# A four-layer graph network on one core: values stationary in the attention, three fp32r passes in the gates

### What does this kernel compute?

```python
# layer 1, after messages m were summed per node into agg
gi = agg @ W_ih.T + b_ih                  # 1024x512 by 512x1536
gh = h @ W_hh.T + b_hh                    # 1024x512 by 512x1536
r = sigmoid(i_r + h_r); z = sigmoid(i_z + h_z)
n = tanh(i_n + r * h_n)
h_new = (1.0 - z) * n + z * h
# layer 2: attention over edges, 8 heads of 64 features
q, k, v = split(x @ W)
aw = einsum('ehf,ehf->eh', q[src] * scaling, k[dest])
alpha = softmax of aw over the edges of one src
out = segment_sum(alpha[:, :, None] * v[dest], src)
```

### What does the change do?

In the attention the values become the stationary operand, in matmuls of 64 stationary columns; four units of a head are weighed together, into partitions 0 to 63 and 64 to 127 of one bank. The result is copied, turned back by TensorE and divided. The scores of unit u + 1 are issued in iteration u, and ScalarE's copies of unit u - 2 stand in front of the exponential of unit u. The results share three buffers instead of two and two. In the gates, all 24 products are three fp32r passes from block 1 on. For that the load of the counts moves behind the gates, the sums of the counts move to the last eight of 24 groups of projections, and the masks still wait for all eight sums. Several semaphores of the early planning are merged into two.

```diff
@@ sync: the counts are loaded later
-            sp.wait_ge(t_mm, 2 * NB)
-            sp.wait_ge(s_cnt, 16)
-            sp.dma_start(cnt, cnt_dram).then_inc(s_cback, 16)
...
             sp.wait_ge(gate_mm, NB)
+            sp.wait_ge(s_cnt, 16)
             sp.dma_start(wk_s, wqkv[:, D:2 * D].rearrange("(k p) n -> p k n", p=P)).then_inc(s_wkv, 16)
             sp.dma_start(wv_s, wqkv[:, 2 * D:3 * D].rearrange("(k p) n -> p k n", p=P)).then_inc(s_wkv, 16)
+            sp.dma_start(cnt, cnt_dram).then_inc(s_cback, 16)
@@ GpSimd, gates
                 pool.tensor_tensor(hx_lo[i % 2][:], xt[:, :, s], hx_hi[i % 2][:].bitcast(F32), ALU.subtract).then_inc(hx_split, 1)
+                if i:
+                    n = half_done(pool.tensor_copy(m_hi[i % 2][:], m_t[:, :, s]))
+                    pool.wait_ge(pool_half, n)
+                    pool.tensor_tensor(m_lo[:, :, s], m_t[:, :, s], m_hi[i % 2][:].bitcast(F32), ALU.subtract).then_inc(hx_split, 1)
@@ ScalarE, gates
+            for k, c in late_h:
+                act.activation(whh_hi[k, c][:], whh_s[:, k, c * D:(c + 1) * D], ACT.Copy).then_inc(whh_half_late, 1)
+            act.wait_ge(s_wih, 16)
+            act.wait_ge(s_wih_b, 16)
+            for k, c in late_i:
+                act.activation(wih_hi[k, c][:], (wih_a, wih_b)[k // 2][:, k % 2, c * D:(c + 1) * D], ACT.Copy)\
+                   .then_inc(whh_half_late, 1)
@@ ScalarE, projections
-                if g < NB:
+                if g >= 2 * NB:
+                    n = g - 2 * NB
                     act.wait_ge(s_cback, 16)
-                    if g:
-                        act.wait_ge(cn_out, g)
-                    act.activation(cnt_junk, cnt[:, g, :], ACT.Copy, accum_out=outdeg[:, g:g + 1]).then_inc(cn_out, 1)
+                    if n:
+                        act.wait_ge(cn_out, n)
+                    act.activation(cnt_junk, cnt[:, n, :], ACT.Copy, accum_out=outdeg[:, n:n + 1]).then_inc(cn_out, 1)
@@ ScalarE, attention
             def prob_out(u):
+                n, i = u // 4, u % 4
+                if n >= 2:
+                    act.wait_ge(s_pv, n - 1)
                 for c in range(2):
                     act.wait_ge(s_tr, 2 * u + c + 1)
-                    if u >= 2:
-                        act.wait_ge(s_pv, u - 1)
-                    act.activation(prob_t[:, u % 2, c * 512:(c + 1) * 512], ps[:, 4 + c, :], ACT.Copy)\
-                       .then_inc(s_tout, 1)
+                    act.activation(prob_t[n % 2][c][:, :, i * P:(i + 1) * P],
+                                   ps[:, 4 + c, :].rearrange("p (b n) -> p b n", n=P), ACT.Copy).then_inc(s_tout, 1)
+
+            def turned_out(n):
+                act.wait_ge(s_pv, n + 1)
+                if n >= 2:
+                    act.wait_ge(att_mm, n - 1)
+                act.activation(att_t[:, n % 2, :], ps[:, 6 + n % 2, 0:2 * P], ACT.Copy).then_inc(att_out, 1)
             U = H * NB
-            for u in range(U + 2):
+            act.wait_ge(s_qk[1], 64)
+            for u in range(U + 7):
+                if 2 <= u < U + 2:
+                    prob_out(u - 2)
                 if u < U:
                     exps(u)
-                if u >= 2:
-                    prob_out(u - 2)
+                if u >= 10 and u % 4 == 2:
+                    turned_out((u - 10) // 4)
@@ TensorE, gates
-                    if (k, c) in parts:
-                        three_passes(pe, bank, k, hx_hi[i % 2][:, k, :], hx_lo[i % 2][:, k, :], whh_hi[k, c][:], whh_lo[k, c][:],
-                                     start=start, stop=stop)
+                    if i or (k, c) in parts:
+                        mm = three_passes(pe, bank, k, hx_hi[i % 2][:, k, :], hx_lo[i % 2][:, k, :], whh_hi[k, c][:], whh_lo[k, c][:],
+                                          start=start, stop=stop)
...
+                    else:
+                        if i == 1:
+                            pe.wait_ge(whh_split_late, len(parts) - EARLY + len(late_h) + n + 1)
+                        mm = three_passes(pe, ps[:, q + c, :], k, m_hi[i % 2][:, k, :], m_lo[:, k, s], wih_hi[k, c][:],
+                                          wih_lo[k, c][:], start=(k == 2 and c == 2), stop=(k == 1))
@@ TensorE, attention
-            def weigh(u):
-                h, i = u // NB, u % NB
-                if i == 0 and h >= 2:
-                    pe.wait_ge(s_att, h - 1)
-                for b in range(NB):
-                    if b % 4 == 0:
-                        pe.wait_ge(s_tout, 2 * u + 1 + b // 4)
-                    mm = pe.matmul(ps[:, 6 + h % 2, i * DH:(i + 1) * DH], prob_t[:, u % 2, b * P:(b + 1) * P],
-                                   v_s[:, b, h * DH:(h + 1) * DH], start=(b == 0), stop=(b == NB - 1))
-                mm.then_inc(s_pv, 1)
+            def weigh(n, c):
+                h = n // 2
+                if c == 0 and n >= 2:
+                    pe.wait_ge(s_att, n - 1)
+                pe.wait_ge(s_tout, 8 * n + 7 + c)
+                for b in range(4):
+                    for a in range(2):
+                        mm = pe.matmul(ps[a * DH:(a + 1) * DH, 6 + n % 2, 0:2 * P], v_s[:, 4 * c + b, h * DH:(h + 1) * DH],
+                                       prob_t[n % 2][c][:, b, a * 2 * P:(a + 1) * 2 * P], start=(c == 0 and b == 0),
+                                       stop=(c == 1 and b == 3))
+                if c == 1:
+                    mm.then_inc(s_pv, 1)
+
+            def turn_back(n):
+                pe.wait_ge(att_out, n + 1)
+                for g in range(2):
+                    mm = pe.transpose(ps[:, 6 + n % 2, (2 + g) * P:(3 + g) * P], att_t[:, n % 2, g * P:(g + 1) * P], ident[:])
+                mm.then_inc(att_mm, 1)
             U = H * NB
-            for u in range(U + 3):
-                if u < U:
-                    scores(u)
+            scores(0)
+            for u in range(U + 8):
+                if u + 1 < U:
+                    scores(u + 1)
                 if 2 <= u < U + 2:
                     turn_probs(u - 2)
-                if u >= 3:
-                    weigh(u - 3)
+                if u >= 11 and u % 4 == 3:
+                    turn_back((u - 11) // 4)
+                if 6 <= u < U + 6 and u % 4 == 2:
+                    weigh((u - 6) // 4, 0)
+                if u >= 8 and u % 4 == 0:
+                    weigh((u - 8) // 4, 1)
@@ VectorE, gates
+            dve.wait_ge(gate_mm, 1)
+            for n, (k, c) in enumerate(late_i):
+                dve.wait_ge(whh_half_late, late + n + 1)
+                dve.tensor_tensor(wih_lo[k, c][:], (wih_a, wih_b)[k // 2][:, k % 2, c * D:(c + 1) * D],
+                                  wih_hi[k, c][:].bitcast(F32), ALU.subtract).then_inc(whh_split_late, 1)
@@ VectorE, attention
             def lowest(u):
 
                 dve.wait_ge(s_mm, u + 1)
-                if u >= 2:
-                    dve.wait_ge(s_prob, u - 1)
-                dve.tensor_tensor_reduce(out=logit[:, u % 2, :],
+                if u >= 3:
+                    dve.wait_ge(s_tr, 2 * u - 4)
+                dve.tensor_tensor_reduce(out=logit[u % 3],
...
-            def head_out(h):
-                dve.wait_ge(s_pv, NB * (h + 1))
-                c = slice(h * NB, (h + 1) * NB)
+            def nodes_out(n):
+                h, i = n // 2, n % 2 * 4
+                c = slice(4 * n, 4 * n + 4)
                 link(dve.tensor_scalar(rden[:, c], den[:, c], TINY, None, ALU.max))
                 link(dve.reciprocal(rden[:, c], rden[:, c]))
...
+                dve.wait_ge(att_mm, n + 1)
```

More of the change, by code:

```diff
@@ L142, in gnn_kernel @@
         EARLY = 4
-        whh_hi = {kc: fast(f"whh_hi_{n}", kb, [P, D]) for n, (kc, kb) in enumerate(zip(parts, (56, 58, 68, 70, 48, 50, 136)))}
-        whh_lo = {(k, c): fast(f"whh_lo_{k}_{c}", 138 + 6 * k + 2 * c, [P, D]) for k, c in parts}
+        late_h = ((2, 2), (3, 2), (3, 0), (3, 1), (2, 1))
+        late_i = tuple((k, c) for k in (2, 3, 0, 1) for c in range(3))
+        whh_hi = {kc: fast(f"whh_hi_{n}", kb, [P, D]) for n, (kc, kb) in
+                  enumerate(zip(parts + late_h, (56, 58, 68, 70, 48, 50, 136, 0, 2, 4, 6, 8)))}
+        whh_lo = {(k, c): fast(f"whh_lo_{k}_{c}", 138 + 6 * k + 2 * c, [P, D]) for k, c in parts + late_h}
+        wih_hi = {kc: fast(f"wih_hi_{n}", kb, [P, D]) for n, (kc, kb) in enumerate(zip(late_i, (*range(10, 32, 2), 120)))}
+        wih_lo = {(k, c): fast(f"wih_lo_{k}_{c}", (174 if k < 2 else 108) + 6 * (k % 2) + 2 * c, [P, D]) for k, c in late_i}
         hx_hi, hx_lo = ([fast(f"hx_{n}_{u}", kb, [P, KD, P]) for u, kb in enumerate(kbs)] for n, kbs in
@@ L150, in gnn_kernel @@
         agg_hi, agg_lo = fast("agg_hi", 120, [P, KD, N]), fast("agg_lo", 174, [P, KD, N])
-        m_t = rows(92, KD, N)
+        m_t, m_lo = rows(92, KD, N), fast("m_lo", 92, [P, KD, N])
+        m_hi = [fast(f"m_hi_{u}", 122 + 2 * u, [P, KD, P]) for u in range(2)]
         indeg_all = at(162, 4)
-        rz_s = rows(120, 2, 2 * D)
-        n_s = rows(128, 2, D)
```

(154 more changed lines are left out.)

### Where does the old version spend its time?

The page is one execution under the profiler, slowest core; times in us unless marked ns, Lnnn a source line. Parts: engine busy times, 40 slices in busy tenths (PEclk is TensorE's granted clock), DMA queues, the critical chain, the costliest instruction groups (busy, mean ns, idle before and its releaser), DMA issues.

```text
span 1157.8 us, 18292 instructions
## 1 busy us (share of the span) xinstructions
PE 1032.8 (89%) x5067; PEld 785.5 (68%) x5068; DVE 768.0 (66%) x1408; ACT 602.8 (52%) x931; POOL 364.5 (31%) x375
## 2 busy tenths in 40 slices
PE   6575994799999999997999999599899999996997
PEld 2233772577777777775855555378699999996786
DVE  5684952699898988986534454653376666666665
ACT  2345530799898889885111222262355555554330
POOL 1332103577777777773220100200030000003060
PEclk9676897899999999998899999899999999998899
DMA  7002416888888888883620000236522222202101
GB/s 254 1 1 83 183 74 224 255 259 261 259 261 261 257 262 262 259 263 113 269 91 1 1 1 0 73 127 201 145 56 55 56 56 56 55 1 107 40 19 55
DMA packets 62582, 152.18 MB, mean 131 GB/s; under 512 B 8240, under 2 KB 25392, under 8 KB 62256
## 3 DMA queue, kind: packets, MB, share of 16 engines
q1 hardware_dynamic: 41392, 82.08, 22.0%
q0 software_dynamic: 21120, 69.22, 19.1%
HBM read 130.30 MB, written 20.97 MB: 131 GB/s over the span
## 4 chain that ended last, share of the span: by engine, by line
PE 62%; POOL 15%; DVE 9%; issue 8%; ACT 2%; DMA 2%; SPq 1%; DVEq 0%; ACTq 0%
POOL arena L512 15%; PE ps L1031 9%; PE ps L963 7%; PE ps L324 5%; PE ps L326 5%; PE ps L325 5%; PE ps L1010 5%; PE ps L1019 5%; PE ps L884 4%; PE ps L785 3%; PE ps L957 3%; PE ps L899 3%; DVE arena L1225 3%; DMA arena<-in_attr_t_dram 1%; PE ps L1083 1%
## 5 line engine op out<-in xcount | busy, mean ns | idle before, releaser
L512 POOL DMA_INDIRECT arena<-messages_dram,src_i x264 | 253.6, 961 | 147.6 <-issue 137.3
L1351 DVE SCALAR_TENSOR_TENSOR msg_lo<-ps,msg_hi 128x1024 fp32r<-128x1024 f32 x132 | 161.5, 1224 | 9.2 <-ACT msg_hi L670 2.8
L661 ACT ACTIVATE ps<-arena 128x1024 f32<-128x1024 f32 x132 | 135.7, 1028 | 29.2 <-DMA arena<-messages_dram,src_i 17.0
L670 ACT ACTIVATE msg_hi<-ps 128x1024 fp32r<-128x1024 f32 x132 | 133.8, 1013 | 2.5 <-PE ps L884 2.4
L884 PE MATMUL ps<-w1e_hi,attr_hi 128*128 128x512 f32 x264 | 108.7, 412 | 29.0 <-ACT ps L661 27.5
L1453 DVE CUSTOM_DVE_ANT_0 arena<-ps,arena 128x1024 f32<-128x1024 f32 x64 | 78.3, 1225 | 82.8 <-PE ps L1010 82.6
L1031 PE MATMUL ps<-arena 128*128 128x64 f32 x1024 | 121.3, 272 | 0.0
L730 ACT ACTIVATE arena<-arena,low 128x1024 f32<-128x1024 f32 x64 | 73.4, 1149 | 91.3 <-DVE low L1453 91.3
L1031 PEld LDWEIGHTS ps<-arena 128*128 128x128 f32 x1024 | 119.3, 192 | 0.0
L899 PE MATMUL ps<-msg_hi,oh_edge 128*128 128x512 f32 x264 | 104.7, 397 | 2.9 <-DVE msg_lo L1351 2.4
L884 PE MATMUL ps<-w1e_hi,attr_lo 128*128 128x512 f32 x264 | 103.9, 394 | 0.0
(11 more groups left out here) (280 smaller groups left out, 1941.4 us busy)
## 6 DMA issues: line engine op xcount, KB each, us to landing
arena<-in_attr_t_dram SPq DMA_DIRECT2D x132, 128.0 KB, 4.0
queries_keys_dram<-stage SPq DMA_DIRECT2D x16, 512.0 KB, 2.8
k_h<-queries_keys_dram SPq DMA_DIRECT2D x16, 512.0 KB, 6.9
arena<-messages_dram,src_i POOLq DMA_INDIRECT x264, 4.1
counts_dram<-arena SPq DMA_DIRECT2D x1, 4096.0 KB, 13.1
turned_counts_dram<-arena SPq DMA_DIRECT2D x8, 512.0 KB, 2.6
arena<-counts_dram SPq DMA_DIRECT2D x1, 4096.0 KB, 15.6
q_h<-queries_keys_dram SPq DMA_DIRECT2D x16, 256.0 KB, 5.1
```

The source lines that it names most:

```text
L512: pool.indirect_dma_start(out=gath[:, u, j * D:(j + 1) * D], out_offset=None, in_=p_dram, in_offset=bass.IndirectOffsetOnAxis(ap=src_i[:, ...
L661: act.activation(pair(u), gath[:, u % SLOTS, :], ACT.Copy).then_inc(seeded, 1)
L670: act.activation(msg_hi[:, u % PAIRS, :], pair(u), ACT.Relu).then_inc(hi_set, 1)
L1351: dve.scalar_tensor_tensor(msg_lo[:, u % PAIRS, :], pair(u), 0.0, msg_hi[:, u % PAIRS, :].bitcast(F32), ALU.max, ALU.subtract).then_inc(lo ...
```

### What were the times without the change?

| what | value |
|---|---|
| time, median of 3 | 1162.23 us (1159.97 to 1162.64) |
| the profiled execution | 1159.86 us, span 1157.8 us |
| TensorE matmul busy | 1032.8 us, 89% |
| VectorE, ScalarE, GpSimd busy | 768.0, 602.8, 364.5 us |
| last value projection to first score product | from 823.40 to 824.51 us |
| end of the weighing | 1060.2 us |
| one mask of missing edges (VectorE, 8 in all, 128x1024) | 689 ns |
| one sum of a row block of counts (ScalarE, 8 in all) | 1051 ns, and 192 ns for its readout |
| readout of an accumulated sum on VectorE (128x1) | 82 to 83 ns |
| one exponential (128x1024), one copy of half a unit (128x512) on ScalarE | 1149 ns, 584 ns |

### What was predicted before the run?

The prediction took TensorE to bound both changed stages, attention and gates. From 1162 us it took 38 for attention and 20 for gates and added 7 for masks: 1111 us, range 1096 to 1153.

### Faster or slower?

The edit saved 5.1% of the run time.

The changed kernel takes 1103.05 us (median of 4, 1102.73 to 1104.18) against 1161.99 us (1159.97 to 1162.64): a ratio of 0.9494, 95% interval 0.9479 to 0.9509, or 59 us less. The profiled execution has a span of 1101.3 us, 56.5 less than before (of the kernel before the profiler took an execution of 1159.86 us, 2.1 under the median).

| mark | before | after | difference so far |
|---|---|---|---|
| first product of the gates | 581.47 | 583.00 | +1.53 |
| last pass of the projections | 823.40 | 803.51 | -19.89 |
| first score product | 824.51 | 810.65 | -13.86 |
| first sum after the attention | 1061.52 | 1005.02 | -56.50 |
| end of the span | 1157.8 | 1101.3 | -56.5 |

What follows compares the result with a forecast made beforehand.

Steps and rivals of the forecast that it cites:

- Halves side by side: Attention weighing: two halves writing different partitions run together, so weighing falls from 1.71 to 0.87 us a unit.
- in turn: Attention weighing, other case: halves one after the other, 1.74 us a unit, nothing saved; kernel about 1151 us.
- The time of a unit: Attention: TensorE 2.8 us, VectorE about 2.8, with waits between them 3.0 a unit instead of 3.59; 38 us saved.
- VectorE's 2.8: Attention: VectorE's two passes, 1.23 and 1.25 us, make 2.65 with readouts, about 2.8 a unit with the division.
- waits behind bursts of weighing: Attention, strongest opposing case: halves in turn, VectorE and ScalarE wait too, 3.9 us a unit; kernel 1169 us.
- Gates: Gates: seventeen products in seven blocks go from 0.87 to about 0.68 us, 22 us saved, 20 after splits.
- The 2: Gates: 2 us taken off the saving for splits, which run on other engines, mostly under TensorE.
- 0.217 us a pass: Gates: three fp32r passes take 3 x 0.217 = 0.65 us a product, there about 0.68.
- Masks: Before the attention: edge masks wait for the late degree sums; 8 x 0.69 us and 1.25 lie bare, 7 us lost.

### Why the prediction came close, and what it left out

The prediction was 1111 us, range 1096 to 1153; the kernel takes 1103.05. The main cause of the gain: in the attention, where TensorE was busy without a gap, the weighing of the values became shorter because two matmuls of 64 stationary columns (the operand that is loaded into TensorE ahead of a pass) run side by side, and the scores, issued one unit ahead, let that time be used; a unit is 128 nodes of one head, 64 in all. The attention shrank from 237.0 to 194.4 us, 42.6 of the 56.5 us between the two spans. Neither part does it alone: with the old weighing in the new order the kernel took 1143.2 us, with the new weighing in the old order 1145.5 us.

- **Halves side by side.** The prediction asked whether the two halves, which write partitions 0 to 63 and 64 to 127, run together (0.87 us a unit) or in turn (1.74, nothing saved), and bet on together. That held: 16 passes, the weighing of two units, take 1.88 us, 0.94 a unit; 8 steps of 0.216 are 1.73 a burst, and the rest is lost at its ends. With the same passes queued half after half the burst took 2.79 us and the kernel 1131.9 us, so the neighbours in the queue matter, and not only the 64 columns. The Trainium skill, TensorEngine Tiling (Array Packing), Key Properties, says that different tiles can load weights and multiply in parallel; this trace agrees, with 1.88 us for 16 passes where 16 steps in turn would be 3.5.
- **The time of a unit: the term that was mis-sized.** The prediction put 3.0 us, 2.8 each for TensorE and VectorE and 0.2 for waits between them, and saved 38 us. Two units take 5.68 us, or 5.89 with a turning back, 2.9 each, with TensorE busy 40.00 of 40 us: the waits allowed for don't reach it. VectorE's 2.8 was too much. It added the durations of the two passes, 1.23 and 1.25 us, but in the trace before and after the next instruction starts 1.15 us after each of them; VectorE is busy 35.2 of 40 us, about 2.5 a unit. From the first score product to the last the attention became 45.7 us shorter, and what lies behind the last one 3.1 longer (15.0 us in place of 12.0): 42.6 in all.
- **The order of scores and copies: the step that was left out.** The prediction named the order nowhere and took all of the attention's gain from the weighing; waits behind bursts of weighing it looked for only if the halves ran in turn. The halves run together, and the order is needed all the same. With the scores of a unit behind the burst in TensorE's queue the kernel took 1128.6 us, 25.5 more: VectorE waited 41.1 us for scores in the 180 us looked at, and TensorE in turn 16.7 us for VectorE's products. With ScalarE's copies also behind the exponentials it took 1145.5 us, and the whole gain was gone. The copies' place alone changes nothing: 1103.5 us with the exponentials in front. The kernel before had the scores behind a weighing too, and VectorE waited 62.4 us for them in 210 us, but TensorE never waited. That points to VectorE's room as the difference, 28.7 of 40 us busy before and 35.2 now; whether that or the longer burst (1.88 us in place of 1.71) counts more, no run separates. So the forecast came near in part by luck: the change already held the order that the sum took for granted.
- **Gates.** The forecast was 20 us: 22 from cheaper products, 2 taken off for making the high and low parts. The stage with the projections shrank by 21.4 us, and with the gates alone put back the kernel was 20.8 us slower. The 2 did not show as waits: while VectorE made twelve of the low parts, 10.3 us from 603.67 us on, TensorE was busy 20.00 of 20 us (600 to 620). One reading was off without harm: 0.217 us a pass came from a count of 46 in 10 us that takes in passes cut by the ends. In the gates after the change 36 passes lie between the starts at 611.68 and 619.84 us, 0.227 each, and three of these are the 0.68 us that the sum used.
- **Masks.** The forecast was 7 us lost, since the masks of missing edges wait for sums that now come last. The last projection pass and the first scores lie 7.14 us apart, 1.11 before: 6.0 lost, and 4.90 of it are the eight masks (0.61 us each in a row, for which the prediction put 0.69).
- **Not foreseen, and small.** The gates began 1.53 us later than before. The edge stage ahead of them began at 210.0 us before and at 211.5 after, and from there to the gates it is 371.5 us in both. In the profiled executions of kernels that share the first part of the change that start lies between 210.1 and 212.2 us, so scatter covers it.

In sum: -38 forecast and -42.6 measured in the attention, -20 and -21.4 in the gates, +7 and +6.0 at the masks.

### What carries over to other kernels?

Where a full TensorE multiplies with only 64 moving columns, it can pay to make the small operand stationary, in 64-column halves that alternate in the queue: here that part went from 1.71 to 0.94 us a unit. But the gain shows only if the other engines keep up. Once a unit was 2.9 us and VectorE busy 35 of 40 us, scores that stood behind a burst made VectorE and TensorE wait for each other; in the kernel before, with 3.59 us a unit, scores behind a weighing had cost nothing. Look for a producer that is ready but stands in its engine's queue behind something long, and don't only add up busy times. And an engine that waits proves nothing by itself: ask whether the wait comes back to the engine that is full.

### What did the runs show of the hardware that was not expected?

Two halves overlap even if all passes of one are queued ahead of those of the other, but not at once: the second began about four steps of 0.216 us after the first, ahead of passes that stood before it in the queue, and 16 passes took 2.79 us, against 1.88 us alternating. Short passes of 128 stationary and 64 moving columns took 0.107 us each, and passes of 64 stationary and 256 moving ones, with twice the products, 1.88 / 16 = 0.118.
